# Two layers of attention and routed experts: the experts' first weights copied within SBUF in place of a DRAM load per tile

**Profile.** One profiled execution on the slowest core, in us unless ns is written; L12 is line 12 of the kernel. 1 busy time (PEld: TensorE's weight loads), 2 busy tenths in 40 slices (PEclk: granted clock), 3 DMA queues, 4 the chain that ended last, 5 costly groups with the idle time before them and its releaser, 6 DMA issues.

```text
span 624.7 us, 13734 instructions
## 1 busy us (share of the span) xinstructions
PE 509.0 (81%) x3601; PEld 439.1 (70%) x3602; DVE 317.3 (51%) x1237; ACT 339.2 (54%) x1062; POOL 238.5 (38%) x270
## 2 busy tenths in 40 slices
PE   3689996896698993999999889889678499999910
PEld 1357875685598983999859856667557499999900
DVE  6668889765564220111426536999857432113224
ACT  1266774554367661667736666777436166666600
POOL 4031111077005778550501158773117006345045
PEclk9779997988599995999989998999979699999965
DMA  5099500022457764798826321111001468688432
GB/s 179 12 306 338 195 19 18 1 75 75 148 154 218 242 186 125 209 290 232 265 79 186 110 82 43 56 52 35 22 21 69 135 182 228 221 222 238 150 126 92
DMA packets 75144, 87.97 MB, mean 141 GB/s; under 512 B 8554, under 2 KB 46402, under 8 KB 75092
## 3 DMA queue, kind: packets, MB, share of 16 engines
q1 hardware_dynamic: 68948, 74.76, 39.3%
q0 software_dynamic: 6144, 12.60, 6.6%
HBM read 61.08 MB, written 22.06 MB: 133 GB/s over the span
## 4 chain that ended last, share of the span: by engine, by line
PE 27%; DVE 12%; issue 10%; POOL 9%; DMA 3%; ACT 1%; POOLq 0%; ACTq 0%; SPq 0%; DVEq 0%
PE ps_s L619 10%; PE ps_o L626 10%; POOL yg L778 5%; POOL H L836 2%; PE ps_a L611 2%; DVE stats L1130 2%; POOL xs_scratch L768 2%; DVE negm L1197 2%; DVE acc L1230 1%; PE ps_s L480 1%; DMA ys_scratch<-yt 1%; PE ps_o L532 1%; DVE X L1209 1%; PE ps_s L516 1%; DMA yg<-ys_scratch,slot 1%
## 5 line engine op out<-in xcount | busy, mean ns | idle before, releaser
L961 ACT ACTIVATE hTm<-ps_s,b1T 128x128 f32<-128x128 f32 x512 | 146.6, 369 | 81.9 <-PE ps_s L619 80.9
L768 POOL DMA_INDIRECT xs_scratch<-H,slot x96 | 92.7, 966 | 140.3 <-DVE eid L1335 112.2
L626 PE MATMUL ps_o<-W,hTm 128*128 x1024 | 139.2, 280 | 7.0 <-ACT hTm L961 7.0
L619 PE MATMUL ps_s<-xT,W 128*128 128x128 f32 x1024 | 143.4, 285 | 0.0
L1380 DVE TENSOR_TENSOR yt<-ps_o,B 128x128 f32<-128x128 f32 x128 | 37.3, 292 | 201.1 <-PE ps_o L626 192.4
L626 PEld LDWEIGHTS ps_o<-W,hTm 128*128 128x128 f32 x1024 | 128.1, 196 | 8.1 <-issue 8.1
L619 PEld LDWEIGHTS ps_s<-xT,W 128*128 128x128 f32 x1024 | 130.5, 199 | 1.8
L778 POOL DMA_INDIRECT yg<-ys_scratch,slot x80 | 78.3, 979 | 76.7 <-issue 32.2
L532 PEld LDWEIGHTS ps_o<-V,probT 128*128 128x128 f32 x512 | 69.7, 199 | 31.3 <-issue 27.1
L516 PE MATMUL ps_s<-hT,gT 128*128 128x512 f32 x128 | 70.8, 642 | 5.7 <-ACT gT L846 5.7
L532 PE MATMUL ps_o<-V,probT 128*128 128x128 f32 x512 | 70.3, 283 | 2.0 <-ACT probT L846 2.0
(11 more groups left out here) (186 smaller groups left out, 599.9 us busy)
## 6 DMA issues: line engine op xcount, KB each, us to landing
W<-in_L_ffn_W_dram SPq DMA_DIRECT2D x128, 256.0 KB, 3.1
xt<-xs_scratch SPq DMA_DIRECT2D x64, 128.0 KB, 2.6
ys_scratch<-yt SPq DMA_DIRECT2D x64, 128.0 KB, 3.3
H<-Hc SPq DMA_DIRECT2D x16, 256.0 KB, 2.3
xs_scratch<-H SPq DMA_DIRECT2D x1, 3072.0 KB, 17.5
X<-in_L_attn_q_dram SPq DMA_DIRECT2D x8, 256.0 KB, 4.6
xs_scratch<-H SPq DMA_DIRECT2D x1, 2048.0 KB, 9.6
out_dram<-X SPq DMA_DIRECT2D x8, 256.0 KB, 2.3
```

Of the source, the lines that this page charges most:

```text
L619: last = mm(ps_s[:, r % 2, c * P:(c + 1) * P], W1[:, r, c * P:(c + 1) * P], xT[:, r % 2, :], start=True, stop=True)
L626: last = mm(ps_o[:, r % 2, 0:D], hTm[:, r % 2, c, :], W2[L][:, bass.ds(e, 1), c, :].rearrange("p a d -> p (a d)"), start=(c == 0), stop=(c ...
L768: g.indirect_dma_start(out=xs_d[grp], out_offset=bass.IndirectOffsetOnAxis(ap=slot[:, grp, c:c + 1], axis=0), in_=H[:, FIRST[L][grp] * J + ...
L961: last = fn(hTm[:, r % 2, c, :], ps_s[:, r % 2, c * P:(c + 1) * P], ACT.Gelu if L == 0 else ACT.Relu, bias=b1T[L][:, bass.ds(e * HC + c, 1)])
```

**Starting point.**

- time, median of 3: 627.03 us
- the profiled execution's own time: 626.48 us
- its span in the trace: 624.7 us
- mean granted TensorE clock: 0.902
- TensorE matmul busy: 509.0 us (81%)
- TensorE weight load busy: 439.1 us (70%)
- VectorE busy: 317.3 us (51%)
- ScalarE busy: 339.2 us (54%)
- GpSimd busy: 238.5 us (38%)
- DMA moved: 87.97 MB, 141 GB/s on average
- loads of `W1` among it: 128 issues of 256 KB, 3.1 us from issue to landing

**Reference program.**

```python
global_idx, weights = _route(tokens, uzman_embeddings, onbellek_durumu)
h = jnp.einsum('nd,edh->enh', tokens, W1) + b1[:, None, :]     # E, D, H = 8, 128, 512
h = jax.nn.gelu(h, approximate=False)
out_all = jnp.einsum('enh,ehd->end', h, W2) + b2[:, None, :]
out_sel = out_all[global_idx, jnp.arange(N)[:, None]]
out = jnp.sum(weights[..., None] * out_sel, axis=1)
```

**Change tried.** All eight first weights of a layer (2 MB) are loaded into a new SBUF tile `W1all` by two DMAs at the head of the layer, those of layer 1 once layer 0 has staged its last tile. VectorE copies the 128x512 block of a tile's expert from it into the ring `W1`, three tiles ahead, right behind a bias addition, and TensorE waits for that copy. For this VectorE reads seven expert ids per quad in place of four. The loads per tile, and SyncE's reads of the expert ids, are gone.

```diff
+        W1all = sb("W1all", [P, E, HID])
         W1 = sb("W1", [P, 4, HID])
...
-            def weights(L, e, q, r, first=False):
-
-                if not first:
-                    sp.wait_ge(up_mm[L], BIAS + q * 4 + (r - 3))
-                sp.dma_start(W1[:, r, :], W1_D[L][bass.ds(e, 1), :, :].rearrange("a d h -> d (a h)")).then_inc(w1_in[L][r], 16)
+            def load_w1(L):
+                for h in (0, 1):
+                    sp.dma_start(W1all[:, 4 * h:4 * h + 4, :], W1_D[L][4 * h:4 * h + 4].rearrange("e d h -> d e h")).then_inc(w1_in[L], 16)
...
-                e = experts(SP, q)
                 load(L, g, q, 0, first)
-                weights(L, e[0], q, 0, first)
-                weights(L, e[1], q, 1, first)
                 if stores == 2:
                     store(L, g_a, q - 2, 1)
                 load(L, g, q, 1, first)
-                weights(L, e[2], q, 2, first)
-                weights(L, e[3], q, 3, first)
...
             for L in (0, 1):
+                if L == 1:
+                    sp.wait_ge(w1_staged[0], ALL[0])
+                load_w1(L)
                 for q in range(NB - 1):
                     keep(L, q)
...
             def up(L, q, r):
 
-                pe.wait_ge(w1_in[L][r], (q + 1) * 16)
+                pe.wait_ge(w1_staged[L], q * 4 + (r + 1))
...
-            def quad(L, q, between=()):
-
-                e = experts(DVE, q)
+            def stage(L, r, e):
+
+                v.tensor_copy(W1[:, r, :], W1all[:, bass.ds(e, 1), :].rearrange("p a h -> p (a h)")).then_inc(w1_staged[L], 1)
+
+            def quad(L, q, between=(), last=False):
+
+                e = experts(DVE, q, 4 if last else 7)
                 for r in range(4):
                     expert_out(L, q, r, e[r])
+                    if r == 0 or not last:
+                        stage(L, (r + 3) % 4, e[r + 3])
                     if r < len(between):
                         between[r]()
...
+                dve.wait_ge(w1_in[L], 32)
+                first = experts(DVE, 0, 3)
+                for r in range(3):
+                    stage(L, r, first[r])
                 router_out(L, NB - 1)
```

More of the change, by code:

```diff
@@ L173, in adaln_kernel @@
         eidf = sb("eidf", [P, MAX_NT])
-        eid = sb("eid", [P, max(ALL)], I32)
+        eid = sb("eid", [P, max(ALL) + 4], I32)
         crow = sb("crow", [NB, 4, D])
@@ L240, in adaln_kernel @@
         ld = [[sem(f"ld_{L}_{h}") for h in (0, 1)] for L in (0, 1)]
-        w1_in = [[sem(f"w1_in_{L}_{r}") for r in range(4)] for L in (0, 1)]
+        w1_in = sem2("w1_in")
+        w1_staged = sem2("w1_staged")
         st = [[sem(f"st_{L}_{h}") for h in (0, 1)] for L in (0, 1)]
@@ L272, in upto, with experts @@
             return min(n, NB)
-        def experts(engine, q):
+        def experts(engine, q, n=4):
             return nc.values_load_multi_w_load_instructions(
-                eid[0:1, bass.ds(q * 4, 4)], engines=[engine], min_val=0, max_val=E - 1,
+                eid[0:1, bass.ds(q * 4, n)], engines=[engine], min_val=0, max_val=E - 1,
                 skip_runtime_bounds_check_because="it counts experts up to E - 1")[1]
@@ L1444, in _ @@
                         quad(0, NQ - GROUPS[0][0] + b, [lambda: ln1_stats(1, b),
-                                                        lambda: deviations(1, b - LEAD[1], False, True, False)])
+                                                        lambda: deviations(1, b - LEAD[1], False, True, False)], last=b == GROUPS[0][0] - 1)
                     dve.wait_ge(mod_in[1], 16 * MOD_PARTS)
                 else:
-                    quad(1, NQ - 1)
+                    quad(1, NQ - 1, last=True)
             for c in range(GT[1][1]):
```

**Outcome.**

| | before | after |
|---|---|---|
| time, median | 626.45 us (4 runs) | 633.05 us (4 runs, 630.83 to 634.5) |
| span of the profiled execution | 624.7 us | 630.0 us |
| mean granted TensorE clock | 0.902 | 0.910 |
| VectorE busy | 317.3 us | 364.7 us |
| DMA moved | 87.97 MB | 58.60 MB |

What follows compares the result with a forecast made beforehand. TensorE was taken to set the pace in the expert stages. The terms 1.5 + 3 - 0.5 + 1.8 summed to +5.8 us; 632.5 us was predicted, range 627.0 to 640.0.

Steps and rivals of the forecast that it cites:

- copies come late where VectorE also routes: Second group's routing: copies fit VectorE's idle time in steady stretches but not here; +1.5 us in layer 0, +1.8 in layer 1.
- Taking the 128 loads away frees nothing: Steady expert stages: no TensorE wait in the trace's lists names a weight load, so removing them gains nothing there.
- The copy, put at 0.5 us: VectorE, one 128x512 copy per tile: 0.5 us, scaled from the 0.32 us of a 128x320 cast.
- Three copies in the routing chain of layer 0: Layer 0, bias addition to expert ids, VectorE without idle time: three copies arrive in full at the chain's end, +1.5 us.
- absorbed as forecast by the gap: Layer 0: TensorE's delay ahead of its 11.78 us standstill for the scattered rows was to be absorbed.
- Copies holding up GpSimd's scatters: Layer 0's 40 scatters: about 21 copies of 0.5 us fall into them; 0 to 10 us possible, 3 us taken.
- SyncE's reads of ids: After the layer 0 gap: SyncE reads no expert ids ahead of its row load, -0.5 us.
- Copies and id reads in layer 1's routing quads: Layer 1's second group of four tiles, no gap behind: copies and three more register reads delay TensorE, +1.8 us.

Runs made afterwards that it cites:

- thin copies: Changed kernel with every copy cut from 512 to 32 columns, all waits, id reads and loads as they are: 626.89 us, ratio 1.0002.

**Why the forecast came out at the right time, with wrong terms.**

The forecast was 632.5 us (627 to 640), from a sum of +5.8 us on the 627.0 us known then (which gives 632.8), and 633.05 us was measured, +6.6 us. The direction was right, and so was the mechanism that copies come late where VectorE also routes. That the sum came out is luck: it put the copies at 6.3 us, where they cost 15 with all that belongs to them, and the removed loads at nothing but the 0.5 us of their id reads, where they give 8.

**The main cause of the measured +6.6 us** is the length of the 128 copies on VectorE, 0.42 us each: with copies of 32 in place of 512 columns, 0.17 us each, and all else as in the changed kernel, the time is that of the kernel before (626.9 us, ratio 1.0002). Without any copies, waits for them and additional id reads the kernel takes 618.0 us. So these cost 15 us, against which the removed loads give 8 us; about 8 of the 15 us remain with the short copies. With the long copies made but not waited for by TensorE it takes 622.2 us: by the ratios about 5 of the 15 us are VectorE's additional work, and 9 come only with TensorE's wait for its weights and what follows from it.

**"Taking the 128 loads away frees nothing": the step that failed.** It was argued from the waits of TensorE, none of which names a weight load. But a load can cost without TensorE waiting for it. Without loads and copies the kernel is 8 us under the kernel before; with the loads put back, unread and waited for by ScalarE alone, it is at 623.8 us, so that by the ratios about 6.6 of the 8 us return, give or take 4 us (an estimate from the two intervals). In the kernel before a sign stood in SyncE's own timeline:

```profile
278.45 2.95 SPq L360 DMA_DIRECT2D W<-in_L_ffn_W_dram  x2
281.45 0.43 SPq L365 DMA_DIRECT2D ys_scratch<-yt  x1
281.93 0.47 SPq L306 DMA_DIRECT2D MB<-mod_scratch  x1
283.07 0.38 SPq L354 DMA_DIRECT2D xt<-xs_scratch  x1
```

The first line covers two loads and the time between them. Each issue takes 0.35 us, and the second stands at the head of the queue from 278.80 to 281.05 until TensorE has freed its place in the ring of four tiles; the store and the row load come behind it. Over the expert stage of layer 0 SyncE stands for 59.5 us in such waits; without the loads it stands in others there, for bias additions and for the tiles' transposes, so this is no price. How far this order of the queue, the traffic (the DMA engines' busy share is 0.86 in the steady stretch, 0.46 after the change) and the granted clock each make the 6.6 us isn't shown. In the profiled executions 5.0 of the 9.3 us that the loads bring back lie between the last tile of layer 0 and the first of layer 1, mostly where no load per tile runs.

**The copy, put at 0.5 us:** it is drawn at 0.42 us and pushes the next operation back by 0.33. The Trainium skill says, in "VectorE: DVE Perf Modes", section "Mode 2×_2P", that a copy within SBUF can take two float32 elements per cycle and an operation on two tensors can't. This trace agrees in that the copy is the shorter one: 0.42 us against 0.68 us for a two-input operation on 128x512.

**Three copies in the routing chain of layer 0, put at +1.5 us:** +1.0 us (8.83 us for 7.83). TensorE's delay, 3.7 us by tile 11, was absorbed as forecast by the gap in which TensorE waits for the scattered rows (11.78 us before, 9.25 after). Behind the gap, where 4.0 us were forecast by the terms for the chain, the scatters and the id reads, 1.1 us were left (246.31 for 245.17).

**Copies holding up GpSimd's scatters, put at 3 us of 0 to 10:** +0.75 us for 40 scatters; it follows the number of copies (38.3, 39.1, 40.8 us of scatter time with none, one and two per tile); this is the term that was most oversized. The Trainium skill has the rule in "SBUF — State Buffer", section "Who interferes with whom": VectorE in a two-port mode and GpSimd shut each other out of a shared pair of ports, and whoever comes first keeps it for the whole instruction. The trace agrees, and more busy time goes the other way: a copy that meets one of GpSimd's 1.04 us element-wise operations takes up to 1.17 us, and the 128 copies are busy for 58.1 us, an estimated 4.7 more than at their median of 0.417.

**SyncE's reads of ids, put at -0.5 us:** from the last scatter to the row load it takes 2.29 us in place of 2.65, -0.36.

**Copies and id reads in layer 1's routing quads, put at +1.8 us:** between its tiles 80 and 91 the delay grows by 1.4 us.

**What wasn't in the sum.** The quads with layer norm work were taken for steady ones. From tile 63 to 79 the changed kernel loses 1.25 us; four copies there run against GpSimd's operations and last 0.6 to 0.8 us longer each. From tile 60 to 63, where the results of a batch are combined, it loses 0.5 us. From the last tile of layer 0 to the first of layer 1, where no copy runs until the end, it loses 1.5 us more, and TensorE's clock is low at other places there. In windows from 20 to 30 us behind the last bias addition of layer 0 the clock is 0.83 in the changed kernel and 1.00 in the kernel before, here in this order:

```profile
382.44:392.44 10.00, 9.44 (x45) 6.69 (x46) 5.76 (x27) 4.63 (x11) 7.78 (x9) 0.83 0.15 40
```

```profile
379.93:389.93 10.00, 9.75 (x61) 7.34 (x61) 8.30 (x41) 6.68 (x17) 7.72 (x9) 1.00 0.16 45
```

The pair alone would mislead, since the kernel before has a low stretch of its own 5 us earlier: over the 30 us from 2 us ahead of that bias addition the clock is 0.89 after and 0.94 before. Nor does the clock explain the loss by itself: with thin copies it is 0.94 over the same 30 us, and 1.8 us are lost between these tiles all the same. Whether these 1.5 us belong to the change isn't settled. They are part of the 5.3 us between the two spans, and the run without copies gained 2.4 us in the same place, so that 3.9 of its 15 us against the changed kernel arise where hardly any copy runs.

**What to carry to other kernels.**

A transfer that the busiest engine never waits for isn't free for that: 128 loads that TensorE was never seen to wait for cost 6.6 us when they were put back. Look for what stands behind a load in its queue while the load waits for its place, before "it frees nothing" goes into a sum. And work moved to an engine with half its time idle is priced in the stretches where that engine is full: a copy of 0.42 us per tile, hidden in most tiles, cost 15 us with the waits and id reads that came with it. Two remedies follow from where TensorE waits, and neither was tried here: to issue such a copy ahead of the long operations that it would stand behind, or to give it more lead than the longest of them. Last, an experiment that gives the old time back can be two effects that cancel: copies of 32 columns, with their waits and id reads, still cost the 8 us that taking the loads away had given.

**What the runs showed of the hardware that wasn't expected.**

- A 128x512 float32 copy within SBUF lasts 0.42 us alone, and 1.05 to 1.17 us when it begins during an element-wise operation of GpSimd of 1.04 to 1.10 us. An indirect DMA issue of GpSimd that began 0.04 us after a copy had begun took 1.21 us in place of 0.96.
- The next independent operation of VectorE starts 0.33 us after such a copy, though the copy is drawn 0.42 us long.
- The 16 us around the last gather of a batch in layer 0, near tiles 60 to 63, ran at a granted clock of 0.89 in the four kernels in which ScalarE waited 1.82 to 2.44 us for a gather, and at 1.00 in the four in which it waited 0.91 to 1.80 us. The latter were 1.1 to 2.5 us faster than the kernel before from tile 60 to 63, more than the wait itself explains (0.9 us at most); the former were no faster. The kernels without loads per tile are in both groups.
